# A third row buffer in the last layer, x1 rows asked for ahead of the stores, and three reorderings around them

## The chip, the cores and the metric

The kernel runs on all 8 cores of one Trainium2 chip. Each core works alone on its sixteen tiles of 128 query rows (2048 of the 16384 rows), with no exchange between cores. The time is the device time in microseconds (us) of the slowest core.

## The reference, cut to what matters

```python
# x: (2, 8192, 1024)
kv = x @ W.T; K, V = kv[..., :d], kv[..., d:]
attn = softmax(x @ K^T + causal mask)
x1 = layernorm(x + (x + attn @ V))
h = silu((x1 @ w1.T) * s1) * ((x1 @ w2.T) * s2)     # 1024 -> 4096
h = gelu((h @ h1.T) * sh1)                          # 4096 -> 4096
h = gelu((h @ h2.T) * sh2)                          # 4096 -> 4096
out = layernorm(x1 + (h @ w3.T) * s3)               # 4096 -> 1024
```

Inputs and result are float32; the products are made in bfloat16.

## The kernel before

Every engine has a program written out by hand; nothing is scheduled by a tool. An engine runs its program in order, and semaphores with a name (`HS`, `HTF`, `W3EV`) order the engines among each other. The 218 KiB of SBUF of a partition are one arena in which tiles of different stages lie on top of each other.

**Stages.** First attention over pairs of 1024 keys and 128 query rows. Then the gate layer: sixteen steps `p`, each for two halves `u` of the columns, each half with seven products P1 to P7 (a Strassen-Winograd scheme: seven block products for eight), for two matrices `w`. Its operands are differences of blocks of `gx`, which VectorE (DVE) forms in `gate_forms_dve`: T1 and T3 (`part` 0), then T2 and T4 (`part` 1). Then two wide layers (h1, h2) for row half 0 and the last layer for it, and the same for row half 1. The stages `st` 0 to 3 of the wide layers have 16 groups `g` each, so g = 32 is the first group of row half 1. A group is seven products of 16 matmuls, in the order P1 P7 P6 P2 P5 P4 P3 (L627). P7 needs the form T3 and the weight difference S3, P6 needs T2, P4 needs T4.

**The weights of a wide group.** GpSimd's queue (POOL) loads four quarters A11, A12, A21, A22 of a group into a ring of nine 4 KiB buffers `hr`, with a cast from float32. A21 and A22 have two buffers each. `hA22[1]`, that of odd groups, lies at 164 KiB. DVE makes S3 (L925), S1 and S2 (L933, L935) and S4 (L943) of them.

**The last layer.** PE multiplies a row half's 4096 hidden columns by `w3` (L640). Row tiles n = 0 to 3 come in the first part (24 of 32 blocks for all four tiles together, then the rest tile by tile), and n = 4 to 7 one after the other, 64 matmuls each; rows 8 to 15 likewise in row half 1. For each row tile DVE scales the product into `y` (L1034, `W3EV`), adds the x1 row and sums it (L1037), ACT squares `y` (L1340, into the buffer of the x1 row, `FACT`), DVE and ACT make the scale of the norm (L1047, L1343, L1345), and DVE applies it (L1050, `RES`). SP's queue stores `y[n % 2]` (L307, `OUT0` and `OUT1`) and then asks for x1 row n + 2 (L294). There are two `y` and two `x1r` buffers. The scaling of row n waits until the store of row n - 2 has landed.

**Between the row halves.** For row half 1 the gate layer's results come back from DRAM: ACT's queue asks for two of the four blocks ahead of row 0 (`RB0`, L1374 and L1375) and for the other two ahead of row 4 (`RB2`, the same lines), 2 MB each. DVE makes the weight differences of group 32 after row 5 (`next_forms_dve(e, 1)`), T1 (L1095), T3 (L1097) and T2 (L1100) in the middle of row 6, and T4 (L1104) after row 7. T1 also waits until PE has read the first 8 blocks for row 7, since it is written over that quarter of `w3`. ACT finishes row 7 inside group 32: after the copy of P7 (L1307) it runs `rows_act(7)` and loads the Gelu table, and only then copies P6 (L1312), for which P5 waits. The copies of groups 32 and 33 write over `y`, and wait for the stores of rows 6 and 7.

```python
            if n == 6:
                self.next_forms_dve(e, 2)      # T1, norm of row 6, T3, T2
            else:
                self.rows_norm_dve(e, n)
            if n in (5, 7):
                self.next_forms_dve(e, n - 4)  # 1: S3 S1 S2 S4;  3: T4
```

Of the kernel before, what the change touches and what calls it, by code (L numbers as in the profile page):

```python
# [114 lines left out]
def W3N(n):  # L115

    rb, tb = n // 8, n % 4
    if n == 15:
# [28 lines left out]
        "W3MM W3EV FST FACT TAIL RES OUT0 OUT1").split()  # L147


class KB:  # L150

    def __init__(self):
# [74 lines left out]
        self.w3 = [at(f"w3b{k}", 16 * k, [128, 8, 1024], BF16) for k in range(10)]  # L227
        self.y = [at(f"y{i}", 200 + 4 * i, [128, 1024], F32) for i in range(2)]
        self.s3b = at("s3b", 208, [128, 1024], F32)
# [18 lines left out]
    def sync_program(self, e):  # L248
# [31 lines left out]
        for rb in range(2):  # L280
            for st in (2 * rb, 2 * rb + 1):
                for g in range(15):
                    e.wait_ge(s["HACT"], HA(16 * st + g, 6))
                    e.dma_start(out=self.b12scr[st][:, g, :], in_=self.hst[g % 2][:]).then_inc(s[f"HST{g % 2}"], 16)
                e.wait_ge(s["HST0"], 16 * 8 * (st + 1))
                e.wait_ge(s["HST1"], 16 * 7 * (st + 1))
                e.wait_ge(s["HMM"], HM(16 * st + 15, "P1"))
                for k, (lo, hi) in enumerate(ROWS):
                    e.dma_start(out=self.blk[OUTS[st]["C12"]][:, lo:hi, :],
                                in_=self.b12scr[st][:, lo:hi, :]).then_inc(s[f"B12R{k}"], 16)  # L290
            def load_x1r(n):
                if n >= 2:
                    e.wait_ge(s["FACT"], 3 * (n - 2) + 1)
                e.dma_start(out=self.x1r[n % 2][:], in_=self.x1scr[n]).then_inc(s[f"X1R{n % 2}"], 16)  # L294

            e.wait_ge(s["X1S0"], 16 * 8)
            e.wait_ge(s["X1S1"], 16 * 8)
            load_x1r(8 * rb)
            load_x1r(8 * rb + 1)
            for n in range(8 * rb, 8 * rb + 8):  # L300
                e.wait_ge(s["RES"], n + 1)
                if n == 15:
                    e.dma_start(out=self.outd[n][:, 0:512], in_=self.y[1][:, 0:512]).then_inc(s["OUT0"], 16)
                    e.wait_ge(s["RES"], n + 2)
                    e.dma_start(out=self.outd[n][:, 512:1024], in_=self.y[1][:, 512:1024]).then_inc(s["OUT1"], 16)
                    break
                e.dma_start(out=self.outd[n], in_=self.y[n % 2][:]).then_inc(s[f"OUT{n % 2}"], 16)  # L307
                if n + 2 < 8 * rb + 8:
                    load_x1r(n + 2)
        e.wait_ge(s["OUT0"], 16 * 9)  # L310
        e.wait_ge(s["OUT1"], 16 * 8)


    def gpsimd_program(self, e):
# [43 lines left out]
        for g in range(64):  # L358
# [7 lines left out]
            if g == 0:  # L366
                load_a22(0)
            elif g + 1 < 64 and g not in (16, 31, 48):
                e.wait_ge(s["HMM"], HM(g - 1, "P6"))
                e.wait_ge(s["HS"], 4 * g)  # L370
                load_a21(g + 1)
# [4 lines left out]
            if g == 0:  # L376
                e.wait_ge(s["GMM"], GM(15, 1, "P3", 1))
                load_a21(1)
                load_a22(1)
            elif g + 1 < 64 and g != 31:  # L380
                e.wait_ge(s["HMM"], HM(g - 1, "P4"))
                if g in (16, 48):
                    load_a21(g + 1)
                load_a22(g + 1)
            if g % 32 == 31:
# [388 lines left out]
    def gate_forms_dve(self, e, u, part):  # L774

        s = self.s
        lo, hi = slice(512 * u, 512 * u + 512), slice(1024 + 512 * u, 1536 + 512 * u)
        b11, b12 = self.gx[:, 0:4, lo], self.gx[:, 0:4, hi]
        b21, b22 = self.gx[:, 4:8, lo], self.gx[:, 4:8, hi]
        t = self.gt[u]  # L780
        if part == 0:
            e.wait_ge(s["TRCP"], TRN["X", 15 if u else 11] + 1)
            if u:
                e.wait_ge(s["X1S0"], 16 * 8)
                e.wait_ge(s["X1S1"], 16 * 8)
            e.tensor_sub(out=t["T1"][:], in0=b12, in1=b11).then_inc(s["GTF"], 1)
            e.tensor_sub(out=b12, in0=b22, in1=b12).then_inc(s["GTF"], 1)
            return
        e.wait_ge(s["GTF"], 4 * u + 1)
        e.tensor_sub(out=t["T2"][:], in0=b22, in1=t["T1"][:]).then_inc(s["GTF"], 1)  # L790
        e.wait_ge(s["GTF"], 4 * u + 3)
        e.tensor_sub(out=t["T4"][:], in0=b21, in1=t["T2"][:]).then_inc(s["GTF"], 1)

# [19 lines left out]
    def attention_dve(self, e):  # L813
# [40 lines left out]
    def gate_unit_dve(self, e, p, u):  # L854
# [19 lines left out]
        if p == 0 and u == 0:  # L874
            self.gate_forms_dve(e, 1, 0)
        q = p + 16
        e.wait_ge(s["GACT"], GA(p, u, 7))
        e.wait_ge(s["GDVE"], GD(p, u, 1))
        if p:
# [8 lines left out]
                               op0=Alu.mult, op1=Alu.mult).then_inc(s["GDVE"], 1)  # L888
        if p == 0 and u == 0:
            self.gate_forms_dve(e, 1, 1)  # L890
        e.wait_ge(s["GMM"], GM(p, u, "P3", 1))
        e.wait_ge(s["GACT"], GA(p, u, 9))
        if p:
            e.wait_ge(s[f"GST{2 * u + 1}"], 16 * p)
        e.scalar_tensor_tensor(out=self.gst[2 * u + 1][:], in0=self.bank(4),
                               scalar=self.s2s[:, p:p + 1], in1=self.sil[1][:],
                               op0=Alu.mult, op1=Alu.mult).then_inc(s["GDVE"], 1)
        if u == 0 and p + 1 < 16:
            self.gate_sums_dve(e, p + 1)

    def gate_dve(self, e):
        s = self.s
        for p in range(16):
# [119 lines left out]
    def rows_evict_dve(self, e, n):  # L1023
# [6 lines left out]
        if n in (0, 1, 8, 9):  # L1030
            e.wait_ge(s["HACT"], HA(32 * (n // 8) + 31, 6))
        if n >= 2:
            e.wait_ge(s[f"OUT{n % 2}"], 16 * (n // 2))
        e.tensor_mul(out=self.y[n % 2][:], in0=self.bank(2 * tb, 2), in1=self.s3b[:]).then_inc(s["W3EV"], 1)  # L1034
        e.wait_ge(s["W3EV"], n + 1)
        e.wait_ge(s[f"X1R{n % 2}"], 16 * (n // 2 + 1))
        e.scalar_tensor_tensor(out=self.y[n % 2][:], in0=self.x1r[n % 2][:], scalar=1.0, in1=self.y[n % 2][:],  # L1037
                               op0=Alu.mult, op1=Alu.add,
# [5 lines left out]
    def rows_norm_dve(self, e, n):  # L1044
        s = self.s
        e.wait_ge(s["FACT"], 3 * n + 1)
        e.tensor_scalar(out=self.col(RV2_C + n), in0=self.col(VS2_C + n), scalar1=1.0 / 1024.0, scalar2=1e-5,  # L1047
                        op0=Alu.mult, op1=Alu.add).then_inc(s["FST"], 1)
        e.wait_ge(s["FACT"], 3 * n + 3)
        e.tensor_scalar(out=self.y[n % 2][:], in0=self.y[n % 2][:], scalar1=self.col(NMEAN2_C + n),  # L1050
                        scalar2=self.col(RSTD2_C + n), op0=Alu.add, op1=Alu.mult).then_inc(s["RES"], 1)

    def last_rows_dve(self, e):
# [3 lines left out]
        for h in range(2):  # L1057
            c = slice(512 * h, 512 * h + 512)
            e.wait_ge(s["W3MM"], W3N(n) - 1 + h)
            if h == 0:  # L1060
                e.wait_ge(s["OUT1"], 16 * 7)
                e.wait_ge(s["X1R1"], 16 * 8)
            e.tensor_mul(out=self.y[1][:, c], in0=self.bank(6 + h), in1=self.s3b[:, c]).then_inc(s["W3EV"], 1)
            e.wait_ge(s["W3EV"], n + 1 + h)
            e.scalar_tensor_tensor(out=self.y[1][:, c], in0=self.x1r[1][:, c], scalar=1.0, in1=self.y[1][:, c],
                                   op0=Alu.mult, op1=Alu.add,
# [8 lines left out]
        for h in range(2):  # L1075
            c = slice(512 * h, 512 * h + 512)
            e.tensor_scalar(out=self.y[1][:, c], in0=self.y[1][:, c], scalar1=self.col(NMEAN2_C + n),
                            scalar2=self.col(RSTD2_C + n), op0=Alu.add, op1=Alu.mult).then_inc(s["RES"], 1)
# [27 lines left out]
    def last_dve(self, e, rb):  # L1106
        for n in range(8 * rb, 8 * rb + 8):
# [6 lines left out]
            else:  # L1114
                self.rows_norm_dve(e, n)
            if n in (5, 7):
                self.next_forms_dve(e, n - 4)

    def vector_program(self, e):
        self.attention_dve(e)  # L1120
        self.gate_dve(e)
        self.s3_dve(e, 0)
        self.s12_dve(e, 0)
# [160 lines left out]
    def wide_act(self, e, st):  # L1284
# [3 lines left out]
        for g in range(16 * st, 16 * st + 16):  # L1288
# [59 lines left out]
    def scalar_program(self, e):  # L1348
# [3 lines left out]
        for rb in range(2):  # L1352
# [115 lines left out]
```

## Time and profile before

| | |
|---|---|
| median of 3 runs (lowest, highest) | 2995.37 us (2842.88, 3163.2) |
| the profiled execution | 2845.16 us |
| its span, slowest core (core 5) | 2843.4 us |
| spans of the 8 cores | 2835.9 to 2843.4 us |
| PE busy | 2791.1 us |
| DVE, ACT, POOL busy | 1039.5, 738.2, 180.2 us |

The span is the time from the first to the last instruction on a core; 1.8 us of the profiled execution's time lie around it. PE is TensorE's matmul queue, PEld its weight loads, DVE is VectorE, ACT is ScalarE, POOL is GpSimd, SP is the engine that issues most of the stores. A q behind a name (SPq) is the engine's own sequencer, which is where DMAs are issued.

### The profile page before, as it was taken

The numbers are of one execution on the slowest core, as the hardware profiler recorded it, in microseconds if no ns is written. First come the engines' busy times: TensorE is split into PE (matmuls) and PEld (weight loads), VectorE is DVE, ScalarE is ACT, GpSimd is POOL, SyncE is SP. The second block draws the span as 40 slices with busy tenths as digits, with TensorE's granted clock in tenths as the row PEclk, the third lists the DMA queues.
The fourth block names the chain that finished last, engine by engine and source line by source line (L and its number), as shares of the span: only waits on it lengthen the run. The fifth ranks groups of instructions, "written<-read, shape, count | busy, mean of one in ns | idle before, by whom it ended". The sixth has DMA issues, their size and how long they took to land.

```text
span 2843.4 us, 37687 instructions; the slowest of 8 cores (2835.9 to 2843.4 us)
## 1 busy us (share of the span) xinstructions
PE 2791.1 (98%) x13474; PEld 1284.7 (45%) x13474; DVE 1039.5 (37%) x1440; ACT 738.2 (26%) x1222; POOL 180.2 (6%) x344
## 2 busy tenths in 40 slices
PE   6999999999999999999999999998999999999998
PEld 2444444444444444444444444443444444444443
DVE  1334455556566652222252222125222243222203
ACT  1333333344555541111111111111111111111101
POOL 1000000000000000000000000100000000000000
PEclk9999999999999999999999999999999999999999
DMA  9612323832333345555565555694555555555482
GB/s 152 114 34 53 67 55 73 148 82 57 68 67 67 67 93 96 95 95 93 89 121 94 91 91 94 132 215 125 92 91 93 95 113 99 91 95 95 78 156 82
DMA packets 79667, 270.58 MB, mean 95 GB/s; under 512 B 9472, under 2 KB 26496, under 8 KB 70272
## 3 DMA queue, kind: packets, MB, share of 16 engines
q0 software_dynamic: 48960, 209.74, 44.6%
q1 hardware_dynamic: 29952, 50.05, 5.3%
q10 hardware_dynamic: 576, 8.39, 0.8%
q8 instruction: 115, 1.88, 0.3%
q14 instruction: 64, 0.52, 0.1%
HBM read 449.02 MB, written 28.84 MB: 168 GB/s over the span
## 4 chain that ended last, share of the span: by engine, by line
PE 91%; DMA 5%; DVE 2%; issue 1%; ACT 1%; POOL 0%; DVEq 0%; SPq 0%; ACTq 0%; POOLq 0%
PE ps L627 53%; PE ps L560 13%; PE ps L431 8%; PE ps L407 8%; PE ps L640 4%; PE ps L444 2%; DMA w3b<-w3t 2%; PE ps L463 2%; PE psbf L415 1%; DMA x1r<-x1scr 1%; DMA xqs<-xqT 1%; DMA xq<-xqtok 0%; DMA blk<-b12scr 0%; ACT x1r L1340 0%; DVE y L1037 0%
## 5 line engine op out<-in xcount | busy, mean ns | idle before, releaser
L627 PE MATMUL ps<-blk,hr 128*128 128x512 bf16 x7168 | 1549.7, 379 | 10.5 <-DVE blk L1097 8.2
L627 PEld LDWEIGHTS ps<-blk,hr 128*128 128x128 bf16 x7168 | 701.4, 98 | 858.5 <-issue 14.8
L925 DVE TENSOR_TENSOR hr<-hr,hr 128x2048 bf16<-128x2048 bf16 x64 | 78.4, 1225 | 471.0 <-DMA hr<-h1w 241.0
L640 PE MATMUL ps<-w3b,blk 128*128 128x512 bf16 x1024 | 221.8, 379 | 1.7 <-DMA w3b<-w3t 1.6
L949 DVE TENSOR_TENSOR hp<-hp,ps 128x512 f32<-128x512 f32 x64 | 44.0, 687 | 408.5 <-PE ps L627 408.5
L640 PEld LDWEIGHTS ps<-w3b,blk 128*128 128x128 bf16 x1024 | 100.0, 98 | 123.2 <-issue 3.1
L943 DVE TENSOR_TENSOR hr<-hr,hr 128x2048 bf16<-128x2048 bf16 x64 | 78.4, 1225 | 166.4 <-PE ps L627 166.0
L431 PE MATMUL ps<-xRA,pt 128*128 128x512 bf16 x576 | 130.5, 379 | 2.5 <-DVE oacc L758 2.2
L407 PE MATMUL ps<-xTA,gx 128*128 128x512 bf16 x576 | 130.2, 379 | 1.2 <-DVE gx L819 1.2
L560 PE MATMUL ps<-gT,gs 128*128 128x512 bf16 x512 | 121.1, 379 | 2.1 <-ACT ps L1215 1.5
L560 PE MATMUL ps<-gx,gw 128*128 128x512 bf16 x512 | 121.1, 379 | 0.0
L560 PE MATMUL ps<-gx,gs 128*128 128x512 bf16 x512 | 121.1, 379 | 0.0
L431 PE MATMUL ps<-xRB,pt 128*128 128x512 bf16 x456 | 103.3, 379 | 0.0
L407 PE MATMUL ps<-xTB,gx 128*128 128x512 bf16 x456 | 103.3, 379 | 0.0
L726 DVE SCALAR_TENSOR_TENSOR oacc<-oacc,stats,ps 128x512 f32<-128x512 f32 x112 | 83.0, 747 | 52.1 <-PE ps L431 50.2
L860 DVE TENSOR_TENSOR gp<-gp,ps 128x512 f32<-128x512 f32 x64 | 44.0, 688 | 145.5 <-PE ps L560 145.2
L704 DVE TENSOR_REDUCE stats<-ps 128x1 f32<-128x1024 f32 (+1 forms) x56 | 64.9, 1158 | 84.1 <-PE ps L407 81.4
L1147 ACT ACTIVATE pb<-ps,stats 128x1024 bf16<-128x1024 f32 (+1 forms) x72 | 75.9, 1054 | 67.3 <-DVE stats L699 67.2
L1307 ACT COPY hp<-ps 128x512 f32<-128x512 f32 x64 | 37.5, 586 | 186.8 <-PE ps L627 186.8
L407 PEld LDWEIGHTS ps<-xTA,gx 128*128 128x128 bf16 x576 | 55.8, 98 | 66.8 <-issue 1.6
L1312 ACT COPY hu<-ps 128x512 f32<-128x512 f32 x64 | 37.5, 586 | 181.3 <-PE ps L627 181.3
L431 PEld LDWEIGHTS ps<-xRA,pt 128*128 128x128 bf16 x576 | 54.7, 98 | 62.3 <-issue 3.3
(143 smaller groups left out, 2128.1 us busy)
## 6 DMA issues: line engine op xcount, KB each, us to landing
hr<-h1w POOLq DMA_DIRECT2D x128, 512.0 KB, 5.2
hr<-h2w POOLq DMA_DIRECT2D x128, 512.0 KB, 5.2
gw<-wg POOLq DMA_DIRECT2D x16, 1024.0 KB, 10.3
w3b<-w3t POOLq DMA_DIRECT2D x16, 1024.0 KB, 31.7
xTA<-xkT POOLq DMA_DIRECT2D x8, 1024.0 KB, 15.8
xRA<-xkR POOLq DMA_DIRECT2D x8, 1024.0 KB, 15.2
gscr<-gst SPq DMA_DIRECT2D x64, 128.0 KB, 3.4
blk<-gscr ACTq DMA_DIRECT2D x4, 2048.0 KB, 15.6
```

What stands on the lines that cost most here:

```text
L407: mm = e.matmul(self.bank(2 * (p % 2) + kh), self.gx[:, dk, m * 128:(m + 1) * 128], self.xT[b][:, kh, dk, :], start=(dk == 0), stop=(dk == 7))
L431: mm = e.matmul(self.bank(6 + h), self.pt[p % 2][:, ks * 128:(ks + 1) * 128], self.xR[b][:, ks, h * 512:(h + 1) * 512], start=(ks == 0), s ...
L444: mm = e.matmul(self.bank(6 + h), self.ot[m % 2][:, fb * 128:(fb + 1) * 128], self.wv[:, fb, h * 512:(h + 1) * 512], start=(fb == 0), stop ...
L463: mm = e.matmul(self.bank(ib), self.wk[:, d, ib * 128:(ib + 1) * 128], self.xqs[q][:, d, :], start=(d == 0), stop=(d == 7))
L560: mm = e.matmul(self.bank(b), left[:, i, :], right[:, i, :], start=(new and i == 0), stop=(i == 3), skip_group_check=True)
L627: mm = e.matmul(self.bank(b), left[:, i, :], self.blk[ops[right]][:, i, :], start=(new and i == 0), stop=(i == 15), skip_group_check=True)
L640: return e.matmul(self.bank(2 * tb + oh), rows[f // 16][:, f % 16, tb * 128:(tb + 1) * 128], self.w3[W3BLK[rb][f // 8]][:, f % 8, oh * 512 ...
L704: e.reduce_max(out=self.col(NMT_C + p4), in_=self.bank(b, nh), axis=AX.X, negate=True).then_inc(s["STAT"], 1)
L726: e.scalar_tensor_tensor(out=o, in0=o, scalar=self.col(ALPHA_C + p4), in1=self.bank(6 + h), op0=Alu.mult, op1=Alu.add).then_inc(s["PVEV"], 1)
L925: e.tensor_sub(out=self.hS3[:], in0=self.hA11[:], in1=self.hA21[g % 2][:]).then_inc(s["HS"], 1)
L943: e.tensor_sub(out=self.hS4[:], in0=self.hA12[:], in1=self.hA21[g % 2][:]).then_inc(s["HS"], 1)
L1147: e.activation(out=self.pb[p % 3][:, 0:512 * nh], in_=self.bank(2 * (p % 2), nh), func=Act.Exp, bias=self.col(NEGM_C + m), accum_out=self. ...
```

## The change

- A third buffer `y[2]` at 164 KiB, on top of `hA22[1]`. Row n uses `y[n % 3]`; the scaling of row n waits for the store of row n - 3. A semaphore `OUT2` counts its stores.
- SP's queue asks for x1 row n + 2 before it waits for row n's result and stores it, not after.
- The load of A21 for group 33 moves behind that of A12 for group 32 in POOL's queue, and the load of A22 for group 33 waits for the store of row 5 (`OUT2` at 32), since it writes over `y[2]`.
- ACT's queue asks for `RB2` ahead of row 2, not row 4.
- DVE makes the weight differences of group 32 after row 4, not row 5.
- Gate layer: T4 is a part of its own. For u = 1, T2 follows T1 and T3 at once, and T4 comes behind the last result of step 0's half 0.
- DVE makes S3 of group 0 in the middle of the last forms of the gate layer (after T3), not behind them.

```diff
-        self.y = [at(f"y{i}", 200 + 4 * i, [128, 1024], F32) for i in range(2)]
+        self.y = [at(f"y{i}", o, [128, 1024], F32) for i, o in enumerate((200, 204, 164))]
...
             for n in range(8 * rb, 8 * rb + 8):
+                if n + 2 < 8 * rb + 8:
+                    load_x1r(n + 2)
                 e.wait_ge(s["RES"], n + 1)
...
-                e.dma_start(out=self.outd[n], in_=self.y[n % 2][:]).then_inc(s[f"OUT{n % 2}"], 16)
-                if n + 2 < 8 * rb + 8:
-                    load_x1r(n + 2)
+                e.dma_start(out=self.outd[n], in_=self.y[n % 3][:]).then_inc(s[f"OUT{n % 3}"], 16)
...
-            elif g + 1 < 64 and g not in (16, 31, 48):
+            elif g + 1 < 64 and g not in (16, 31, 32, 48):
...
                 e.wait_ge(s["HMM"], HM(g - 1, "P4"))
-                if g in (16, 48):
+                if g in (16, 32, 48):
                     load_a21(g + 1)
+                if g == 32:
+                    e.wait_ge(s["OUT2"], 16 * 2)
                 load_a22(g + 1)
...
+        if part == 2:
+            e.wait_ge(s["GTF"], 4 * u + 3)
+            e.tensor_sub(out=t["T4"][:], in0=b21, in1=t["T2"][:]).then_inc(s["GTF"], 1)
+            return
...
         if p == 0 and u == 0:
             self.gate_forms_dve(e, 1, 0)
+            self.gate_forms_dve(e, 1, 1)
...
-        if p == 0 and u == 0:
-            self.gate_forms_dve(e, 1, 1)
...
+        if p == 0 and u == 0:
+            self.gate_forms_dve(e, 1, 2)
         if u == 0 and p + 1 < 16:
             self.gate_sums_dve(e, p + 1)
...
             e.tensor_sub(out=b12, in0=b22, in1=b12).then_inc(s["HTF"], 1)
+            if p == 15:
+                self.s3_dve(e, 0)
...
-        if n >= 2:
-            e.wait_ge(s[f"OUT{n % 2}"], 16 * (n // 2))
-        e.tensor_mul(out=self.y[n % 2][:], in0=self.bank(2 * tb, 2), in1=self.s3b[:]).then_inc(s["W3EV"], 1)
+        if n >= 3:
+            e.wait_ge(s[f"OUT{n % 3}"], 16 * (n // 3))
+        e.tensor_mul(out=self.y[n % 3][:], in0=self.bank(2 * tb, 2), in1=self.s3b[:]).then_inc(s["W3EV"], 1)
...
-            if n in (5, 7):
-                self.next_forms_dve(e, n - 4)
+            if n in (4, 7):
+                self.next_forms_dve(e, 1 if n == 4 else 3)
...
-        self.s3_dve(e, 0)
...
-                if n == 4:
+                if n == 2:
                     self.load_gate_rows_act(e, "RB2", 1, "T3", "B22")
```

Row 15 uses `y[0]` where it used `y[1]`, and the waits of groups 32 and 33 on the stores of rows 6 and 7 name the new semaphores.

## Rows read from the trace of the kernel before

**Rows 1.** The page: its first line, and busy time of the engines.

```profile
span 2843.4 us, 37687 instructions; the slowest of 8 cores (2835.9 to 2843.4 us)
...
PE 2791.1 (98%) x13474; PEld 1284.7 (45%) x13474; DVE 1039.5 (37%) x1440; ACT 738.2 (26%) x1222; POOL 180.2 (6%) x344
```

**Rows 2.** Waits of PE, whole span: us in total, times, longest.

```profile
PE ps L627 <- DVE blk L1097: 8.2, 1, 8.2
...
PE ps L560 <- ACT ps L1215: 1.5, 1, 1.5
PE ps L627 <- DVE hr L925: 1.0, 1, 1.0
...
PE ps L560 <- DVE gT L790: 0.6, 1, 0.6
```

**Rows 3.** Timeline of PE, 1790 to 1975: start, us, what, idle before.

```profile
1940.08 3.62 PE L627 MATMUL ps<-blk,hr 128*128 128x512 bf16 x16
1951.88 23.45 PE L627 MATMUL ps<-blk,hr 128*128 128x512 bf16 x101 [8.18 <-DVE blk L1097]
```

**Rows 4.** Windows there: us, busy (count) per engine, granted clock, DMA share, GB/s.

```profile
1944.00:1948.00 4.00, 0.00 (x0) 0.00 (x0) 3.30 (x4) 0.96 (x3) 0.53 (x1) 1.00 0.55 91
1948.00:1951.90 3.90, 0.02 (x1) 0.05 (x2) 3.90 (x2) 0.00 (x0) 0.00 (x0) 0.51 0.54 175
...
1953.00:1954.00 1.00, 1.00 (x4) 0.32 (x3) 1.00 (x1) 0.00 (x0) 0.00 (x0) 0.50 0.00 0
...
1955.00:1956.00 1.00, 1.00 (x7) 0.43 (x5) 1.00 (x2) 0.00 (x0) 0.00 (x0) 1.00 0.00 0
```

**Rows 5.** Timeline of DVE, rows 2 to 6 and the forms, 1895 to 1956.

```profile
1897.53 1.23 DVE L1034 TENSOR_TENSOR y<-ps,s3b 128x1024 f32<-128x1024 f32 x1 [10.74 <-DMA out<-y]
...
1905.62 1.22 DVE L1034 TENSOR_TENSOR y<-ps,s3b 128x1024 f32<-128x1024 f32 x1
...
1911.53 1.22 DVE L1034 TENSOR_TENSOR y<-ps,s3b 128x1024 f32<-128x1024 f32 x1
...
1925.33 1.23 DVE L1034 TENSOR_TENSOR y<-ps,s3b 128x1024 f32<-128x1024 f32 x1 [7.82 <-DMA out<-y]
...
1932.93 1.22 DVE L925 TENSOR_TENSOR hr<-hr,hr 128x2048 bf16<-128x2048 bf16 x1
...
1937.87 1.22 DVE L1034 TENSOR_TENSOR y<-ps,s3b 128x1024 f32<-128x1024 f32 x1
...
1941.19 4.43 DVE L1095 TENSOR_TENSOR blk<-blk,blk 128x8192 bf16<-128x8192 bf16 x1 [0.44 <-issue]
...
1947.11 4.42 DVE L1097 TENSOR_TENSOR blk<-blk,blk 128x8192 bf16<-128x8192 bf16 x1
1951.44 4.42 DVE L1100 TENSOR_TENSOR blk<-blk,blk 128x8192 bf16<-128x8192 bf16 x1
```

**Rows 6.** Timeline of ACT: P6's copy in group 32.

```profile
1962.16 0.59 ACT L1312 COPY hu<-ps 128x512 f32<-128x512 f32 x1
```

**Rows 7.** DMA issues at 1871.32, 1880.95, 1881.39, 1910.92, 1911.68: KB, us to landing.

```profile
blk<-gscr ACTq DMA_DIRECT2D x1, 2048.0 KB, 25.9
...
out<-y SPq DMA_DIRECT2D x1, 512.0 KB, 16.5
...
x1r<-x1scr SPq DMA_DIRECT2D x1, 256.0 KB, 19.6
...
blk<-gscr ACTq DMA_DIRECT2D x1, 2048.0 KB, 17.1
...
out<-y SPq DMA_DIRECT2D x1, 512.0 KB, 13.6
```

**Rows 8.** Timeline of DVE and PE, gate layer, step 0 into half 1.

```profile
677.06 1.22 DVE L790 TENSOR_TENSOR gT<-gx,gT 128x2048 bf16<-128x2048 bf16 x1
...
679.53 0.75 DVE L895 SCALAR_TENSOR_TENSOR gst<-ps,s2s,sil 128x512 bf16<-128x512 f32 x1
...
681.08 1.02 PE L560 MATMUL ps<-gT,gs 128*128 128x512 bf16 x4 [1.52 <-ACT ps L1215]
```

More of the change, by code:

```diff
@@ L146 @@
         "W30 W31 W32 W33 W34 W35 W36 W37 RB0 RB2 S3L X1R0 X1R1 "
-        "W3MM W3EV FST FACT TAIL RES OUT0 OUT1").split()
+        "W3MM W3EV FST FACT TAIL RES OUT0 OUT1 OUT2").split()
 class KB:
@@ L300, in sync_program @@
             for n in range(8 * rb, 8 * rb + 8):
+                if n + 2 < 8 * rb + 8:
+                    load_x1r(n + 2)
                 e.wait_ge(s["RES"], n + 1)
                 if n == 15:
-                    e.dma_start(out=self.outd[n][:, 0:512], in_=self.y[1][:, 0:512]).then_inc(s["OUT0"], 16)
+                    e.dma_start(out=self.outd[n][:, 0:512], in_=self.y[0][:, 0:512]).then_inc(s["OUT0"], 16)
                     e.wait_ge(s["RES"], n + 2)
-                    e.dma_start(out=self.outd[n][:, 512:1024], in_=self.y[1][:, 512:1024]).then_inc(s["OUT1"], 16)
+                    e.dma_start(out=self.outd[n][:, 512:1024], in_=self.y[0][:, 512:1024]).then_inc(s["OUT1"], 16)
                     break
-                e.dma_start(out=self.outd[n], in_=self.y[n % 2][:]).then_inc(s[f"OUT{n % 2}"], 16)
-                if n + 2 < 8 * rb + 8:
-                    load_x1r(n + 2)
-        e.wait_ge(s["OUT0"], 16 * 9)
-        e.wait_ge(s["OUT1"], 16 * 8)
+                e.dma_start(out=self.outd[n], in_=self.y[n % 3][:]).then_inc(s[f"OUT{n % 3}"], 16)
+        e.wait_ge(s["OUT0"], 16 * 6)
+        e.wait_ge(s["OUT1"], 16 * 6)
+        e.wait_ge(s["OUT2"], 16 * 5)
     def gpsimd_program(self, e):
@@ L790, in gate_forms_dve @@
         e.tensor_sub(out=t["T2"][:], in0=b22, in1=t["T1"][:]).then_inc(s["GTF"], 1)
-        e.wait_ge(s["GTF"], 4 * u + 3)
-        e.tensor_sub(out=t["T4"][:], in0=b21, in1=t["T2"][:]).then_inc(s["GTF"], 1)
     def gate_sums_dve(self, e, p, part=None):
@@ L841, in attention_dve @@
         self.gate_forms_dve(e, 0, 1)
+        self.gate_forms_dve(e, 0, 2)
         self.variance_dve(e, 14)
@@ L1031, in rows_evict_dve @@
             e.wait_ge(s["HACT"], HA(32 * (n // 8) + 31, 6))
-        if n >= 2:
-            e.wait_ge(s[f"OUT{n % 2}"], 16 * (n // 2))
-        e.tensor_mul(out=self.y[n % 2][:], in0=self.bank(2 * tb, 2), in1=self.s3b[:]).then_inc(s["W3EV"], 1)
+        if n >= 3:
+            e.wait_ge(s[f"OUT{n % 3}"], 16 * (n // 3))
+        e.tensor_mul(out=self.y[n % 3][:], in0=self.bank(2 * tb, 2), in1=self.s3b[:]).then_inc(s["W3EV"], 1)
         e.wait_ge(s["W3EV"], n + 1)
         e.wait_ge(s[f"X1R{n % 2}"], 16 * (n // 2 + 1))
-        e.scalar_tensor_tensor(out=self.y[n % 2][:], in0=self.x1r[n % 2][:], scalar=1.0, in1=self.y[n % 2][:],
+        e.scalar_tensor_tensor(out=self.y[n % 3][:], in0=self.x1r[n % 2][:], scalar=1.0, in1=self.y[n % 3][:],
                                op0=Alu.mult, op1=Alu.add,
@@ L1049, in rows_norm_dve @@
         e.wait_ge(s["FACT"], 3 * n + 3)
-        e.tensor_scalar(out=self.y[n % 2][:], in0=self.y[n % 2][:], scalar1=self.col(NMEAN2_C + n),
+        e.tensor_scalar(out=self.y[n % 3][:], in0=self.y[n % 3][:], scalar1=self.col(NMEAN2_C + n),
                         scalar2=self.col(RSTD2_C + n), op0=Alu.add, op1=Alu.mult).then_inc(s["RES"], 1)
@@ L1060, in last_rows_dve @@
             if h == 0:
-                e.wait_ge(s["OUT1"], 16 * 7)
+                e.wait_ge(s["OUT0"], 16 * 5)
                 e.wait_ge(s["X1R1"], 16 * 8)
-            e.tensor_mul(out=self.y[1][:, c], in0=self.bank(6 + h), in1=self.s3b[:, c]).then_inc(s["W3EV"], 1)
+            e.tensor_mul(out=self.y[0][:, c], in0=self.bank(6 + h), in1=self.s3b[:, c]).then_inc(s["W3EV"], 1)
             e.wait_ge(s["W3EV"], n + 1 + h)
-            e.scalar_tensor_tensor(out=self.y[1][:, c], in0=self.x1r[1][:, c], scalar=1.0, in1=self.y[1][:, c],
+            e.scalar_tensor_tensor(out=self.y[0][:, c], in0=self.x1r[1][:, c], scalar=1.0, in1=self.y[0][:, c],
                                    op0=Alu.mult, op1=Alu.add,
@@ L1076, in last_rows_dve @@
             c = slice(512 * h, 512 * h + 512)
-            e.tensor_scalar(out=self.y[1][:, c], in0=self.y[1][:, c], scalar1=self.col(NMEAN2_C + n),
+            e.tensor_scalar(out=self.y[0][:, c], in0=self.y[0][:, c], scalar1=self.col(NMEAN2_C + n),
                             scalar2=self.col(RSTD2_C + n), op0=Alu.add, op1=Alu.mult).then_inc(s["RES"], 1)
@@ L1303, in wide_act @@
                 e.wait_ge(s["GDVE"], GD(15, 1, 7))
-            if st == 2 and i < 2:
-                e.wait_ge(s[f"OUT{k}"], 16 * 4)
+            if g == 32:
+                e.wait_ge(s["OUT0"], 16 * 3)
+            if g == 33:
+                e.wait_ge(s["OUT1"], 16 * 3)
             e.wait_ge(s["HMM"], HM(g, "P7"))
@@ L1339, in rows_act @@
         e.wait_ge(s["FST"], 3 * n + 2)
-        e.activation(out=self.x1r[n % 2][:], in_=self.y[n % 2][:], func=Act.Square,
+        e.activation(out=self.x1r[n % 2][:], in_=self.y[n % 3][:], func=Act.Square,
                      bias=self.col(NMEAN2_C + n), accum_out=self.col(VS2_C + n)).then_inc(s["FACT"], 1)
```

## The prediction

> **What bounds the kernel now.** The page first: PE is busy 2791.1 of 2843.4 us of the slowest core, every other engine far less [rows 1]. No matmul is added or taken away, so the change can only win what PE stands idle at the places it touches. The waits of PE come next, whole span: 8.2 us in one piece in front of L627 until DVE's L1097, 1.5 until ACT's L1215 and 0.6 until L790 in the gate layer, 1.0 until L925 [rows 2]. That is 11.3 us, plus what a long pause costs behind itself. The rest of the 52 us is the start, attention and many short gaps, none of which is touched. The 2% that a measurement of this kernel can tell are 57 us, so the answer in those terms is settled by size; the work is to find the few us inside.
>
> **The large wait, read backwards.** P1 of group 32 starts at 1940.08 and ends 3.45 later (16 matmuls, one each 0.216 us; the row's 3.62 has the last one's drain in it), so P7 could start at 1943.5. It starts at 1951.88 [rows 3], 0.35 after T3 (L1097) ends at 1951.53 [rows 5]. The pause costs more than itself: the granted clock is 1.00 in 1944 to 1948, half of it (1.2 of 2.4 GHz) from 1948 on, still so at 1953 with 4 matmuls in a us, and 1.00 again by 1955 [rows 4]. From 1951.88 to 1955 that is 7 matmuls where 14 would go: 1.6 us. P5, three products behind P7, therefore starts at 1951.88 + 10.35 + 1.6 = 1963.8, where 1953.9 was possible. 9.9 us is all that this place can give.
>
> T3 is late because DVE is. T1 starts at 1941.19, 3.32 after row 6 was scaled (1937.87). PE had row 6 ready at 1940.08 - 13.8 = 1926.3. DVE was behind since it waited 10.7 us in front of row 2 and 7.8 in front of row 5 for stores of `y` to land [rows 5].
>
> **The sum for the new order.** Call t the time at which row 4 is scaled (now 1911.53). A row takes DVE 5.91 (1905.62 to 1911.53), the weight differences 4.94 (1932.93 to 1937.87), row 6 up to T1 3.32, T1's start to T3's end 10.34 (1941.19 to 1951.53) [rows 5]. In the new order row 4, the differences, row 5, row 6, T1 and T3 follow each other: T3 ends at t + 5.91 + 4.94 + 5.91 + 3.32 + 10.34 = t + 30.4, unless PE is later, and it isn't: row 6 comes at t + 16.8, past 1926.3 for every t over 1909.5, and T1 at t + 20.1 is past PE's first 8 blocks of row 7 (1926.3 + 3.45 = 1929.7). P7 starts at the later of 1943.5 and T3's end + 0.35. What is late next is ACT: it copies P6 only behind row 7's square and the table load, at 1962.16 to 1962.75 [rows 6], 11.2 after T3's end, and this distance is made of T2, row 7 and ACT's steps, which all follow T3. So P5 starts at the later of P7 + 10.35 and T3's end + 11.3. T4 ends 4.33 + 5.91 + 4.42 = 14.7 after T3's end, and P4, 3.45 behind P5, is due at 14.75: just covered.
>
> P7's copy waits for row 6's store. It was asked for at 1947.1, 9.9 us ahead of P7's end; now the cover is about 8. The nearest stores took 13.6 and 16.5 us [rows 7], beside heavy loads. At that time nothing large is left to move, so I take none; at 13.6 it would cost 2.6.
>
> **How late is t?** Row 4 needs row 3 done and row 1's store landed. Three things decide.
> - The third buffer takes away row 2's wait: DVE is free at 1897.53 - 10.74 = 1886.8 [rows 5].
> - x1 row 2 is asked for after row 0's square, at about 1879.2 for 1881.39, and in front of a 512 KB store. That store took 16.5 us, 31 KB a us; the x1 row behind it 19.6 [rows 7]. Alone in front, 256 KB at that rate land in 8.3 us, at about 1887.5: row 2 no longer waits. Row 0's store now lands behind it, and row 3 needs that one.
> - `RB2` is asked for once ACT is done with row 1, at about 1886 (DVE ends that row at 1886.8), and no longer at 1910.9. ACT's queue is then busy from 1871.3 without a break: `RB0` until 1871.3 + 25.9 = 1897.2, then `RB2` for the 17.1 us that it took [rows 7], until 1914.3. While ACT's queue was busy, SP's moved 31 (row 0's store) to 38 KB a us (row 3's, 512 KB in 13.6) [rows 7]. Between 1879.2 and 1914.3 it so moves 1090 to 1330 KB: x1 row 2, store 0, x1 row 3 (1024 KB) and part of store 1. Store 0 lands at 1899 to 1904, x1 row 3 at 1906 to 1912, store 1 a little past 1914.3.
>
> Ends: t = 1904, where `RB2` takes nothing from SP's queue (store 0 at 1897.5, row 3 at once, row 4 5.9 later), and 1920.2, where SP's queue gets nothing until ACT's is empty (row 3 at 1914.3). By the two rates t is 1915.5 to 1916.7, and I take 1915.5, since one of six weight reloads, some 3 us of traffic, is gone from this stretch.
>
> T3 then ends at 1945.9, P7 starts at 1946.3 after 2.8 us, too short for the clock (it held 1.00 for over 4 us of the old pause [rows 4]), P5 at 1957.2. Won: 1963.8 - 1957.2 = **6.6 us**. At t = 1904 it is 9.9, at 1920.2 only 0.5: the pause would be 7.5 us, and P7 would run at half speed until 1955.
>
> **Gate layer.** In half 1 of step 0, P6 of the second matrix starts at 681.08, 1.52 late, behind ACT's copy, which waits for DVE's L895 (679.53) [rows 8]. Between 677.06 and 679.53 DVE makes T2 and T4, 2.47 us in all and 1.23 each [rows 8]. The change puts T2 ahead (it then also ends before PE wants it, which takes the 0.6 away) and T4 behind L895. So L895, the copy and P6 come one form earlier: **1.3 us**. The bounds are 0 and 2.1 (1.5 + 0.6 [rows 2]). T4 is wanted only by P4, several us on.
>
> **S3 of group 0.** P7 there waits for S3 (1.0 us, [rows 2]). Now S3 goes ahead of T2 and T4. But P7 and P6 also wait for `HTF` at 64, that is for all four forms of step 15, T4 among them. The same five operations stand in front of P7, in another order: **0**, with 1.0 as the upper end, and 0.2 lost if a dependency shows its latency.
>
> **The rest at nothing, and its cover.** SP now waits for row n's square ahead of row n's result; the square is always first, so no store is held. POOL's queue holds A22 of group 33, and behind it A11 of group 33, until row 5's store lands: row 5 ends at t + 16.8 = 1932, and even with 13.6 us it lands at 1946, some 2 us past the end of P1, which is what A11 waits for anyway; group 33 begins at 1964, so no cost. A22 of group 33 is used there too. A21 of group 33 moves behind A12: 40 us of slack. ACT's request for `RB2` waits for PE's first part, over at 1940.08 - 4 x 13.8 = 1884.8, before ACT comes to it. Row half 1 has no reloads; its last rows are paced by PE, and row 15's new wait is for an older store.
>
> **The sum.** 6.6 + 1.3 = 7.9 us off the profiled execution's 2845.16: **2837.2 us**. The spans of the cores lie within 7.5 us [rows 1]. The median of the three runs shown is 2995.37, far above this execution and the lowest run (2842.88); the forecast is made against the profiled one.
>
> **The rivals.**
> - *The loads don't disturb each other* (t up to 1912): no wait is left, 9.9 + 1.3, **2834.0**. Against: store 0 landed just when ACT's first loads did (1897.4 and 1897.2), and store 3 took 13.6 us beside `RB2` [rows 7]. For: SP's queue did move meanwhile. The Trainium skill (DMA: Bandwidth & Descriptors, Queues, rings and completion order) says that each DMA engine takes the queues in turn, a packet at a time. By that rule a longer backlog on ACT's queue does not lower SP's share, which is this case or mine.
> - *SP's queue starves until ACT's is empty* (t about 1920): 0.5 + 1.3, **2843.4**.
> - *The early `RB2` makes it slower.* Beside the reloads of POOL, `RB0` took 25.9 us where `RB2` later took 17.1 [rows 7]. If `RB2`, now beside the same reloads and the stores, takes 25.9 as well, it ends at 1923 and store 1 and x1 row 4 land there; with t at 1926 T3 ends at 1956.4, P5 starts at 1967.7, 3.9 later than now, less 1.3: **2847.8**. It decides from t = 1923.4 on. The same skill page (Issuing engines are not separate DMA queues) says that DMAs of all engines share 16 DMA engines and interleave; that speaks for this case and against moving `RB2` up.
> - *The gain is not there*: another core or a new wait in group 33 takes it: about **2844**.
>
> **Chances.** Forecast (2835 to 2840) 0.5, undisturbed 0.2, starved 0.13, slower 0.1, no gain 0.07. The range, 2832 to 2847, reaches from a little under the undisturbed case to near the slower one. Faster by over 2% 0.01, within 2% 0.98, slower by over 2% 0.01: none of the cases comes near 57 us.
>
> **What would show it.** In the new profile: no wait for a store in front of rows 2 and 5; row 4 scaled at 1915; P7 of group 32 waiting 2 to 3 us for T3 and then full clock; P5 in the same group waiting half a us for ACT; in the gate layer P6 waiting 1.1 or less in place of 1.5 and 0.6; in front of group 0's P7 still 1.0, now with T4 as its cause. I am wrong if x1 row 3, store 0 or store 1 lands after 1918, if group 33 waits for a weight, or if a wait of over 2 us turns up elsewhere.

## The result

The changed kernel takes 2836.8 us (median of 12 executions; nine of them took 2836.0 to 2837.6), where six of twelve executions of the kernel before took 2842.9 to 2844.7: a ratio of 0.9975, 95% interval 0.9966 to 0.9983. That is 0.25% faster, about 7 us. The forecast of 2837.2 us for an execution like the profiled one (2845.16) came out at 2836.35, but not for the reasons given; and set beside the median printed at the top, 2995.37, it reads as a gain of 5% that the change never made. That median, like the upper group of times in every comparison below, is of executions in which cores got a lower clock (26 us longer and more, in all kernels alike); they are left out of the times named, but some of them stand in the ratios of e2, e6 and e11.

**Where the 9 us of the two profiles went.** PE's first matmul of each stage cuts the span into stretches that can be compared core by core. Medians of the 8 cores, in us, worked out from the two traces:

| from the first matmul of ... | before | after | |
|---|---|---|---|
| (start) to the gate layer | 650.1 | 648.3 | untouched; 648 to 650 in all kernels below |
| gate layer to group 0 | 398.70 | 397.37 | after: cores 397.37 to 397.62 |
| group 0 to row half 0's last layer | 776.2 | 776.0 | |
| last layer, to group 32 | 110.9 | 110.8 | |
| group 32 to row half 1's last layer | 783.31 | 779.79 | cores 777.97 to 781.53 |
| last layer, to the end | 119.65 | 118.78 | before: cores 119.55 to 119.65, after: 118.76 to 118.80 |

In the slowest cores (core 5 before, core 7 after) the fifth stretch is 783.71 and 780.31: 3.4 us won where 6.6 were forecast. The gate layer gave 1.3 there and the end 0.8, where nothing was forecast. These three make 5.6 of the 9.0 us between the two spans. The other 3.4 lie in stretches that the change doesn't shorten (2.8 in the start), and are scatter.

The page and PE's waits in the changed kernel, which answer to [rows 1] and [rows 2]:

```profile
span 2834.4 us, 37686 instructions; the slowest of 8 cores (2825.5 to 2834.4 us)
...
PE 2791.4 (98%) x13474; PEld 1284.9 (45%) x13474; DVE 1039.6 (37%) x1440; ACT 738.1 (26%) x1222; POOL 179.8 (6%) x344
```

```profile
PE ps L630 <- DVE blk L1106: 4.1, 1, 4.1
...
PE ps L563 <- ACT ps L1223: 0.9, 1, 0.9
PE ps L630 <- DVE blk L924: 0.9, 1, 0.9
...
PE ps L643 <- DMA w3b<-w3t: 0.3, 1, 0.3
```

The lines have moved: L630 is the wide product, L1106 is T3 (before L1097), L1223 the gate layer's copy, L924 T4 of step 15. The large wait is halved, not gone. PE's timeline there ([rows 3]) and the windows behind it ([rows 4]):

```profile
1935.34 3.62 PE L630 MATMUL ps<-blk,hr 128*128 128x512 bf16 x16
1943.05 32.23 PE L630 MATMUL ps<-blk,hr 128*128 128x512 bf16 x137 [4.10 <-DVE blk L1106]
```

```profile
1940.00:1943.00 3.00, 0.00 (x0) 0.00 (x0) 3.00 (x2) 0.00 (x0) 0.08 (x1) 0.72 0.88 169
1943.00:1945.00 2.00, 1.95 (x5) 0.72 (x6) 2.00 (x1) 0.00 (x0) 0.00 (x0) 0.50 0.58 115
1945.00:1947.00 2.00, 2.00 (x6) 0.73 (x5) 2.00 (x2) 0.00 (x0) 0.00 (x0) 0.50 0.00 0
1947.00:1949.00 2.00, 2.00 (x8) 0.70 (x6) 1.83 (x3) 0.00 (x0) 0.00 (x0) 0.71 0.00 0
1949.00:1951.00 2.00, 2.00 (x11) 0.93 (x10) 0.73 (x3) 1.66 (x3) 0.00 (x0) 1.00 0.00 0
```

The clock was full at the start of 1940 to 1943 and half at its end: a mean of 0.72 puts the fall at about 1941.3, 2.5 us after P1's last matmul was over. It stayed at half until about 1948: 5 and 6 matmuls in 2 us, 11 once it is back. About 12 matmuls ran at half speed, which cost 2.5 us. Counted as in the prediction, from 3.45 us behind P1's start (1938.79), P7 was 4.3 us late. Together that is 6.8 us, what this core's stretch (780.3) lies above the 773.55 that later kernels reach.

Now why T3 was still late. DVE's rows, for [rows 5]:

```profile
1881.96 1.22 DVE L1043 TENSOR_TENSOR y<-ps,s3b 128x1024 f32<-128x1024 f32 x1
1889.74 1.23 DVE L1046 SCALAR_TENSOR_TENSOR y<-x1r,y 128x1024 f32<-128x1024 bf16 x1 [6.56 <-DMA x1r<-x1scr]
...
1900.35 1.23 DVE L1043 TENSOR_TENSOR y<-ps,s3b 128x1024 f32<-128x1024 f32 x1 [6.01 <-DMA out<-y]
1908.14 1.23 DVE L1046 SCALAR_TENSOR_TENSOR y<-x1r,y 128x1024 f32<-128x1024 bf16 x1 [6.56 <-DMA x1r<-x1scr]
...
1912.65 1.22 DVE L1043 TENSOR_TENSOR y<-ps,s3b 128x1024 f32<-128x1024 f32 x1
...
1932.36 4.43 DVE L1104 TENSOR_TENSOR blk<-blk,blk 128x8192 bf16<-128x8192 bf16 x1
...
1938.28 4.42 DVE L1106 TENSOR_TENSOR blk<-blk,blk 128x8192 bf16<-128x8192 bf16 x1
```

Rows 2 and 5 no longer wait for their stores; instead row 2 waits 6.6 us for its x1 row, and row 3 6.0 for store 0 and 6.6 for its x1 row. From row 4 on no row waits for a DMA. The DMA issues of that time, for [rows 7] (the pair of `RB0` at 1866.20, then at 1874.44, 1876.21, 1880.35, the pair of `RB2` at 1880.99, and store 1 at 1882.12):

```profile
blk<-gscr ACTq DMA_DIRECT2D x2, 2048.0 KB, 19.8
...
x1r<-x1scr SPq DMA_DIRECT2D x1, 256.0 KB, 15.2
...
out<-y SPq DMA_DIRECT2D x1, 512.0 KB, 24.1
...
x1r<-x1scr SPq DMA_DIRECT2D x1, 256.0 KB, 27.7
...
blk<-gscr ACTq DMA_DIRECT2D x2, 2048.0 KB, 24.3
...
out<-y SPq DMA_DIRECT2D x1, 512.0 KB, 27.9
```

Each pair's figure is a mean: 19.8 of 14.5 and 25.1, 24.3 of 21.1 and 27.5. So `RB0` was whole at 1891.7 and `RB2` at 1908.8. The 27.5 us of `RB2` (17.1 before) are counted from its request, and for the first 10.3 of them `RB0`, ahead of it in ACT's queue, was not yet whole; behind `RB0` it took 17.2. Meanwhile SP's queue was slow: from 1874.44 to 1908.04 it landed x1 row 2, store 0 and x1 row 3, 1024 KB at 30 KB a us, and store 1 at 1910.0.

The gate layer, for [rows 8]: T2 (L797) now stands ahead and T4 (L786) behind, L900 (before L895) starts 1.3 us earlier relative to the stage's first matmul, and one wait of 0.9 is left of 1.5 and 0.6.

```profile
672.99 1.22 DVE L797 TENSOR_TENSOR gT<-gx,gT 128x2048 bf16<-128x2048 bf16 x1
...
675.45 0.75 DVE L900 SCALAR_TENSOR_TENSOR gst<-ps,s2s,sil 128x512 bf16<-128x512 f32 x1
676.11 1.22 DVE L786 TENSOR_TENSOR gT<-gx,gT 128x2048 bf16<-128x2048 bf16 x1
```

### The profile page after: what moved, and what is told of

Same layout as the page of the kernel before. It is cut to its first block, busy times and chain, and to the rows that moved or that the text cites. A ratio compares the mean times of both kernels' runs of the same rounds, so it can differ in the third digit from the quotient of the medians.

```text
span 2834.4 us, 37686 instructions; the slowest of 8 cores (2825.5 to 2834.4 us)
## 1 busy us (share of the span) xinstructions
PE 2791.4 (98%) x13474; PEld 1284.9 (45%) x13474; DVE 1039.6 (37%) x1440; ACT 738.1 (26%) x1222; POOL 179.8 (6%) x344
## 4 chain that ended last, share of the span: by engine, by line
PE 91%; DMA 5%; DVE 2%; issue 1%; ACT 0%; POOL 0%; DVEq 0%; ACTq 0%; SPq 0%; POOLq 0%
PE ps L630 53%; PE ps L563 13%; PE ps L434 8%; PE ps L410 8%; PE ps L643 4%; PE ps L447 2%; DMA w3b<-w3t 2%; PE ps L466 2%; PE psbf L418 1%; DMA xqs<-xqT 1%; DMA x1r<-x1scr 1%; DMA xq<-xqtok 0%; DMA blk<-b12scr 0%; ACT x1r L1350 0%; DVE y L1046 0%
## 5 line engine op out<-in xcount | busy, mean ns | idle before, releaser
L630 PE MATMUL ps<-blk,hr 128*128 128x512 bf16 x7168 | 1550.6, 379 | 6.8 <-DVE blk L1106 4.1
L630 PEld LDWEIGHTS ps<-blk,hr 128*128 128x128 bf16 x7168 | 701.6, 98 | 855.5 <-issue 12.3
L1309 ACT COPY ps<-ps 128x512 f32<-128x512 f32 x64 | 36.5, 570 | 178.8 <-PE ps L630 178.8
## 6 DMA issues: line engine op xcount, KB each, us to landing
blk<-gscr ACTq DMA_DIRECT2D x4, 2048.0 KB, 23.1
```

The source lines that it names most:

```text
L630: mm = e.matmul(self.bank(b), left[:, i, :], self.blk[ops[right]][:, i, :], start=(new and i == 0), stop=(i == 15), skip_group_check=True)
```

## The experiments

Each kernel is the one before or the changed one with the edit shown. "Stretch" is the fifth of the table (group 32 to row half 1's last layer), "pause" the time from 3.45 us behind the start of P1 of group 32 to the start of its P7, both medians of the 8 cores of the profiled execution. "Profiled time" is one execution. Of e4 only cores 4 to 7 are read, and of e4 and e12 no time.

| kernel | stretch | pause | profiled time |
|---|---|---|---|
| before | 783.3 | 7.4 | 2845.2 |
| changed | 779.8 | 3.9 | 2836.4 |
| e1: gate order alone | 782.7 | 6.9 | 2841.4 |
| e2: changed, `RB2` at row 4 | 773.55 | 0 | 2829.0 |
| e3: changed, x1 behind | 780.9 | 5.1 | 2837.0 |
| e5: changed, counts at group 0 | 778.7 | 3.4 | 2835.2 |
| e6, e11: e2 and e5 together | 773.55 | 0 | 2828.3, 2828.9 |
| e7: as e2, two buffers | 774.8 | 0.9 | 2833.2 |
| e8: before, differences after row 4 | 777.2 | 1.9 | 2838.5 |
| e9: before, third buffer | 781.7 | 6.2 | 2841.9 |
| e10: before, `RB2` at row 2 | 784.2 | 8.9 | 2843.7 |
| e12: before, three semaphores | 782.8 | 7.2 | |

**What such a table can tell.** e1, e5 and e12 change nothing that group 32 waits for. Their stretches still differ from those of the kernel that they are made from by 0.5 to 1.1 us. Where a pause is left, a difference of about 1 us is therefore not shown. Where none is left the stretch repeats: 773.55 in e2, e6 and e11.

**e2, the early `RB2` taken back.**

```diff
-                if n == 2:
+                if n == 4:
                     self.load_gate_rows_act(e, "RB2", 1, "T3", "B22")
```

> The changed kernel, but RB2 is asked for ahead of row 4 again. Theory one (the early RB2 takes SP's share of the DMA engines, so rows 2 and 3 wait for x1 rows and a store): those two waits of 6 us nearly go, row 4 is scaled 6 to 8 us earlier, P7 of group 32 no longer waits for T3, and the stretch from group 32's P1 to the last layer of row half 1 falls from 779.8 to 777 or less; 2 to 3 us faster than the changed kernel. Theory two (the early RB2 is needed, because at row 4 it collides with the store of row 3 and lands just ahead of T1): the waits move to rows 5 and 6, T3 comes no earlier, and the kernel is as fast as the changed one or up to 3 us slower.

Theory one, and beyond its numbers. No pause on any core, stretch 773.55, 6.2 us less than the changed kernel. The rows of DVE, slowest core:

```profile
1881.32 1.22 DVE L1043 TENSOR_TENSOR y<-ps,s3b 128x1024 f32<-128x1024 f32 x1
1888.82 1.23 DVE L1046 SCALAR_TENSOR_TENSOR y<-x1r,y 128x1024 f32<-128x1024 bf16 x1 [6.29 <-DMA x1r<-x1scr]
1894.04 1.23 DVE L1043 TENSOR_TENSOR y<-ps,s3b 128x1024 f32<-128x1024 f32 x1 [0.61 <-DMA out<-y]
...
1899.96 1.22 DVE L1043 TENSOR_TENSOR y<-ps,s3b 128x1024 f32<-128x1024 f32 x1
...
1921.21 1.23 DVE L1043 TENSOR_TENSOR y<-ps,s3b 128x1024 f32<-128x1024 f32 x1 [4.43 <-PE ps L643]
...
1924.60 4.43 DVE L1104 TENSOR_TENSOR blk<-blk,blk 128x8192 bf16<-128x8192 bf16 x1 [0.49 <-PE ps L643]
```

Row 2's wait is as in the changed kernel, so that one isn't `RB2`'s. Row 3's two waits are gone, row 4 is scaled 12.4 us earlier relative to group 32 (medians -35.5 and -23.1), and row 6 and T1 wait for PE, as they should. `RB2` was whole 17.5 us after its request. Ratio to the kernel before 0.9981, 0.993 to 1.0033, so by itself undecided; four of its ten executions took 2829.0 to 2830.8, seven of thirteen of the kernel before 2842.8 to 2845.0.

**e10, the early `RB2` alone** in the kernel before (the same edit the other way round).

> The kernel before, with RB2 asked for ahead of row 2 and nothing else. Theory (its traffic is moved from the store of row 3 onto the store of row 0 and x1 row 2): row 2 is scaled 5 to 8 us later than before, row 5 no longer waits for its store, and T3 comes within 2 us of where it was; P7 waits 6 to 9 us. Rival (RB2 early is harmful by its own 14 us of traffic): T3 comes 5 us or more later and P7 waits over 12 us.

Theory in the main, at the far end: the pause is 7.1 to 11.0, stretch 784.2, 0.8 over before. Rows 2 and 3 have the waits now, row 5 none. Row 2 was scaled only 1.0 us later than before in the median, not 5 to 8, and row 3 10.8 later:

```profile
1893.75 1.23 DVE L1034 TENSOR_TENSOR y<-ps,s3b 128x1024 f32<-128x1024 f32 x1 [10.79 <-DMA out<-y]
1903.33 1.23 DVE L1037 SCALAR_TENSOR_TENSOR y<-x1r,y 128x1024 f32<-128x1024 bf16 x1 [8.35 <-DMA x1r<-x1scr]
1914.05 1.22 DVE L1034 TENSOR_TENSOR y<-ps,s3b 128x1024 f32<-128x1024 f32 x1 [6.12 <-DMA out<-y]
```

Alone it trades row 5's wait for longer ones at rows 2 and 3 and costs 0.8 us, which is within the scatter; beside the other parts it costs 6.2, which is not. The likely reason is that the other parts had taken row 5's wait away already.

**e9, the third buffer alone** in the kernel before (y[2], its semaphore, and the moved loads of group 33).

> The kernel before, with the third buffer y and the moved loads of group 33 that it needs, and nothing else of the change. Theory one (rows 2 and 5 waited for stores, and that alone made T3 late): row 2 waits for its x1 row until some 40 us ahead of group 32, row 5 follows row 4 at once, row 6 is scaled as soon as PE has it, T1 starts as soon as PE has read its blocks, P7 doesn't wait, and the stretch from group 32 to the last layer is 773.6 us. Theory two (x1 rows behind the stores take the place of the stores): row 5 waits for its x1 row beside RB2 until about 12 us ahead of group 32, the weight differences and row 6 come behind it, and P7 waits 2 to 5 us. The stretch at the very end: 2.7 us behind DVE's last operation if the third store semaphore or buffer brings it, 3.5 if another part does.

Theory two in kind: x1 rows, asked for behind the stores, take the stores' place. The pause is longer than it said, 4.7 to 8.4, and the 1.6 us won are little more than the scatter.

```profile
1896.65 1.23 DVE L1044 SCALAR_TENSOR_TENSOR y<-x1r,y 128x1024 f32<-128x1024 bf16 x1 [12.43 <-DMA x1r<-x1scr]
1925.07 1.23 DVE L1044 SCALAR_TENSOR_TENSOR y<-x1r,y 128x1024 f32<-128x1024 bf16 x1 [10.88 <-DMA x1r<-x1scr]
```

**e8, one line of the change alone.**

```diff
-            if n in (5, 7):
-                self.next_forms_dve(e, n - 4)
+            if n in (4, 7):
+                self.next_forms_dve(e, 1 if n == 4 else 3)
```

> The kernel before, with one line moved: the weight differences of group 32 come after row 4 and not after row 5. Theory (DVE stands idle 7.8 us in front of row 5 in the kernel before, so 4.9 us of work fit in there for nothing): T3 ends 4.9 us earlier, P7 waits about 2.5 us in place of 7.4, with the clock up on most cores, and the stretch from group 32 to the last layer falls from 783.3 to about 778, which is at least what the whole change reaches (779.8). Rival (row 5's wait grows with it, or ACT's chain takes over): 781 or more.

Theory. Stretch 777.2, pause 1.9, and on five of eight cores the clock never fell behind it. In its slowest core the wait of 8.2 us has become:

```profile
PE ps L627 <- DVE blk L1097: 3.1, 1, 3.1
```

This one line, without buffer or queue, wins 6.1 us of the stretch; the whole change wins 3.5 (4.6 in e5's profile).

**e7, two buffers again** in e2.

> The changed kernel with RB2 ahead of row 4, but with two buffers y as before the change. Theory one (the third buffer is needed too): row 2 waits for store 0 again, row 5 for the store of row 3 beside RB2, T3 ends 2 to 6 us after the moment P7 could start, P7 waits 1 to 5 us. Theory two (the weight differences ahead of row 5 fill that wait, and x1 rows ahead of the stores do the rest): P7 waits less than 1 us, and the third buffer is worth nothing once RB2 comes late.

Between the two. In the slowest core row 2 waits for store 0 (14.0 us) and row 5 for store 3 (2.4). The pause is 0 to 2.4 over the cores, and the clock stays up on all of them. The third buffer is worth 1.2 us here, and a wait that e2, e6 and e11 don't have stands behind it.

**e3, x1 rows behind the stores again** in the changed kernel.

> The changed kernel, but SP asks for x1 row n + 2 behind the store of row n again. Theory one (x1 row 2 ahead of store 0 is worth its place in the queue): row 2 waits for its x1 row until about 20 us after row 0's store was asked for (now 13), row 3 goes earlier by what its own store comes earlier, and T3 ends 2 to 4 us later; P7 waits 6 to 8 us. Rival (the queue carries the same bytes, whatever comes first): T3 within 1 us of the changed kernel's, the waits only change places.

Theory one in sign, the rival nearly in size: the pause is 5.1 (3.9), the stretch 1.1 us longer, T3 1.2 us later (medians). Row 2's wait grows to 20.1 us and row 3's two shrink to 0.9. That the order of the requests is worth anything is not shown: e5, which doesn't touch it, moved the stretch as far.

**e1, the gate layer alone.**

> The kernel before, with the gate layer's new order of forms alone. Theory: the gate stage (first gate matmul to the first of group 0) shrinks from 398.7 us to 397.4 on every core, and nothing else moves: the wait in front of P7 of group 32 stays 5 to 8.6 us, and the stretch from the last matmul to the end stays 3.5 us behind DVE's last operation. Rival: part of the 1.3 us comes from S3 of group 0, which this kernel doesn't move; then the stage stays above 398.

Theory: 397.37 to 397.41 on all cores, and 119.65 at the end. The order is worth more in some executions. In 11 of the 40 cores of the five kernels with the old order (before, e8, e9, e10, e12) this stage took 400.3 to 400.4, since the clock fell to half behind the waits of 0.6 or 0.8 and 1.5 us; in none of the 64 cores of the changed kernel, e1, e2, e3, e5, e6, e7 and e11 did it fall there. The eight cores of the profile before were all spared, so the prediction couldn't see this.

**e5, the counts at group 0.**

```diff
-HT_END = (dict(T1=64, T3=64, T2=64, T4=64),
+HT_END = (dict(T1=61, T3=62, T2=63, T4=64),
```

> The changed kernel, but P7 of group 0 waits for the first 62 forms of the gate layer and P6 for 63, in place of all 64. Theory (S3's new place won nothing because P7 waited for T4 anyway): the wait in front of that P7 falls from 0.9 to about 0.1 us, and the stage of row half 0's wide layers shrinks by 0.8 us. Rival (S3's new place is worth nothing in itself): the wait stays at 0.9.

Theory, for the wait: of the 0.9 us behind T4 this is left, now behind T2 (L922).

```profile
PE ps L630 <- DVE blk L922: 0.2, 1, 0.2
```

The stage of row half 0 took 774.6 us, and 774.9 and 775.5 in e6 and e11, where the ten kernels with the old counts took 775.5 to 776.7: it shrank by about the 0.8, as far as that scatter lets one say.

**e6 and e11, the version to keep**: e2 and e5 together.

> The changed kernel with RB2 asked for ahead of row 4 and with the counts of the kernel e5 at group 0. Theory one (the early RB2 is the only part of the change that costs, and the pause and the slow clock behind it are all that row half 1 can win): no wait in front of P7 of group 32, the stretch from group 32 to the last layer 773.6 us on every core, the slowest core's span 2826 to 2828, 0.5 to 0.6% faster than the kernel before. Rival (the measured gain of this variant was one lucky execution): spans as those of the changed kernel in most fast runs, about 2836 us.

> The same kernel as e6, timed again, since the ratio of that run had an interval of 0.8%. Theory: 2829 to 2830 us against 2843 to 2844, a ratio of 0.995. Rival (a part of its executions is slow for a cause of its own): a ratio of 0.997 or more, with executions at 2855 to 2860 again.

Both profiles show the stretch at 773.55 on the median core and spans up to 2826.4 and 2826.9. Eight of twelve executions took 2828.3 to 2830.0 in e6 and nine 2828.1 to 2830.4 in e11, where the kernel before took 2841.8 to 2844.6 and 2841.8 to 2844.0. The ratios are 0.9973 (0.9935 to 1.0011) and 0.9912 (0.9873 to 0.9951). The first leaves it open. The second doesn't, but it flatters: four executions of the kernel before at 2870 to 2872 stand in it, and none such of e11. The size, 0.5%, I take from the executions named, which don't overlap in either run. It beats the changed kernel by 7 to 8 us.

**e4 and e12, the end of the kernel.** In e4 row 15 lies in y[1] again (changed kernel); in e12 the stores of the kernel before are counted on three semaphores.

> The changed kernel, but row 15 uses y[1] as before the change. The stretch behind DVE's last operation fell from 3.5 to 2.7 us with the change. If the place of y in SBUF is the cause, the last store takes 3.1 us again and the stretch 3.5; if the number or order of SP's requests is, it stays at 2.3 and 2.7.

> The kernel before with its two buffers y, but with the stores counted on three semaphores in turn, as the changed kernel counts them. Theory (the last store lands 0.9 us sooner in every kernel with three store semaphores, wherever row 15 lies): 2.7 us from DVE's last operation to the end, and the stretch from the last layer of row half 1 to the end 118.8 us. Rival (it is the third buffer, so the place from which row 14 is stored): 3.5 and 119.65. All else as in the kernel before.

Before and after, SP's last waits:

```profile
SPq L311 <- DMA out<-y: 1.5, 1, 1.5
SPq L310 <- DMA out<-y: 1.2, 1, 1.2
```

```profile
SPq L310 <- DMA out<-y: 1.3, 1, 1.3
SPq L311 <- DMA out<-y: 0.6, 1, 0.6
```

In e4 cores 4 to 7 end after 118.8, so the place of row 15 isn't it. In e12 all cores end after 119.7, so the semaphores aren't: the theory falls. e9 ends after 118.79, and e7, the changed kernel without the third buffer and its semaphore (and with `RB2` late), after 119.64, so it is the third buffer with what comes with it. How it makes the very last store land 0.9 us sooner is open.

## Why the prediction was right or wrong

- **What can be won there** (9.9 us): right. The floor is 773.55, the slowest core of before had 783.71, 10.2 above.
- **Gate layer** (1.3 us): right, from the row of one form: 1.33 in all cores but one, which won 1.1. What it did not see is the lower clock that the old order sometimes brought there (e1).
- **S3 of group 0** (0): right, and for its reason, the count of 64: with the count lowered (e5) the wait falls from 0.9 to 0.2.
- **t** (1915.5, 24.6 us ahead of group 32): 1.9 us too early. It was 22.7 ahead in the slowest core and 23.1 in the median. The price of `RB2` held: it was to be whole 17.1 us behind `RB0` and 25.8 ahead of group 32, and was so after 17.2 and 26.5 ahead. So the third rival's price for it (25.9 behind `RB0`) was not paid. What missed is the rate of SP's queue beside it. It was put at 31 to 38 KB a us and was 30. With 31 alone the working gives 1916.7, 23.4 ahead; the prediction took 1915.5, because a weight reload is gone, and no run shows that this helped. x1 row 2 was to land in 8.3 us and took 15.2, so row 2 waited 6.6 where it was to wait for nothing; that changed nothing in t, as row 3 still had 6.0 to wait for store 0.
- The Trainium skill (DMA: Bandwidth & Descriptors, Queues, rings and completion order) says that each DMA engine takes the queues in turn. The trace agrees in that x1 row 2 and store 0 (landed at 1900.3) came through with ACT's queue full, and SP's 30 KB a us are nearly the 31 it had before. It did not make the case "undisturbed" true: x1 row 3 took 27.7 us.
- **The wait of P7** (2.8 us): 4.3, mis-sized by 1.5, from t. The order of DVE and its durations held: T3 ended 30.05 after t for 30.4.
- **The clock**: this step failed, and it is the largest miss. "Too short for the clock" was argued from one pause, in which the clock had held for over 4 us. In the pause of the changed kernel it held for 2.5, and then about 12 matmuls ran at half speed, 2.5 us that the sum has at nothing. Of the forecast 6.6 us, 1.5 went to the longer pause and 2.5 to the clock. The 0.6 put down for ACT's chain came back, since P5 was later than that chain anyway, and the place had 0.2 more to give than was thought. That leaves about 3.4, which is what was measured.
- **The end of the kernel**: no term in the sum, 0.8 to 0.9 won.
- **The sum**: 7.9 forecast and 8.8 between the two profiled executions. Of these 5.6 are gains of the change, and the rest is scatter between two executions. The number was right for the wrong reasons, and in part by luck.
- **The early `RB2`**: the prediction saw that it took SP's share, and its own bound without that, t = 1904 or 36.1 ahead of group 32, is close to what e2 measured (35.5 in the median). But it priced this only as a span for t and never asked what the change would give without the early request. It even says of one rival that the sharing speaks "against moving `RB2` up". With the request taken back the stretch falls by another 6.2 us.

## What to carry to other kernels

Cost each part of a bundle on its own, also against the others: here one line won 6.1 us alone, and one cost next to nothing alone and 6.2 us in company. Here a large load, moved up into a stretch where small urgent transfers shared the DMA engines, made those late and gained nothing by itself; and work put into a wait (e8, 6.1 us) was worth more than taking the wait's cause away (e9, 1.6). Count a pause of PE with the half-speed matmuls behind it, and take a landing time apart into standing behind the queue's earlier load and moving.

## What the hardware showed beyond that

- What a pause costs behind itself did not follow its length. In the profiles here every pause ahead of P7 of 3.5 us or more, up to 11.0, had half-speed matmuls behind it that cost 1.3 to 3.1 us, in no order: 2.9 us after a pause of 5.2 (core 1 of the kernel before), 1.5 after one of 8.4 (its core 5). From 2.2 to 3.5 us about half the pauses were followed by some: in the changed kernel core 2 had 7 behind 3.0 us, and cores 4 and 6 none behind 3.3 and 3.0.
- A 512 KB store that landed in 2.6 us with ACT's and POOL's queues empty (asked for at 1918.72 in the changed kernel) took 24.1 us while ACT's queue was full (store 0).
